# Four units of 512 tokens in flight in a Mamba stage, with one clamp on GpSimd and every engine's work written in a new order

## The chip, the core and the metric

The kernel runs on one core of a Trainium2 chip. The metric is the device time of one execution in microseconds. A core has TensorE (PE in the rows: matmuls, transposes and, as PEld, the loads of their weights), VectorE (DVE), ScalarE (ACT), GpSimd (POOL) and SyncE (SP), which here only issues DMAs. Each engine works through its own list of instructions in order, and the lists meet only in semaphores.

## What is computed

The whole kernel is a two-layer block on 4 sequences of 1024 tokens with 256 features: a Mamba layer, a Fourier layer, attention with relative position bias, and a mixture of experts. The change touches the first two alone, which share one stage:

```python
xz = x @ W_in                       # after a layer norm
xc, z = jnp.split(xz, 2, axis=-1)   # 512 channels each
u = silu(causal_conv4(xc))
dt_raw, B_raw = jnp.split(u @ W_x, 2, axis=-1)   # 16 + 16
dt = jnp.clip(softplus(dt_raw @ W_dt + b_dt), 0.0001, 1.0)
ub = u * (B_raw @ W_Bp)
h = h * (1.0 - dt) + ub             # scan over the tokens
y = (h + D_param * u) * silu(z)
x = x + y @ W_out
x = x + real(ifft(fft(norm(x)) @ w)) + bias   # as one 256x256 matrix
```

## The kernel before

The stage cuts the 4096 tokens into 8 units of 512 tokens (`UNITS_M`); two units make one sequence, and an odd unit takes the state and the last three convolution inputs over from the even one. The 512 channels are four chunks `c` of 128, the partitions; a tile of one chunk is 128 x 512 fp32. The outer loop is over steps. In step `s` unit A = s is projected and convolved, unit B = s-1 is scanned, unit C = s-2 gets its output product, residual and Fourier part, and unit N = s+1 is normalized and transposed ahead. Each engine has this loop written out in its own block, and the calls in it set the order by hand; a call for a unit that doesn't exist is skipped (`live`), so that the first and last steps are thinner. There are UNITS_M + 2 = 10 steps.

The calls that matter, by engine:
- **TensorE**: `turn1`/`turn2` transpose the normalized tokens; `xc_of(A, c)` and `z_of(A, c)` are 6 matmuls each (`split3`, a product of high and low parts, twice); `xp_of` forms `u @ W_x` into `narrow`; `dt_of` and `b_of` go from it to the 512 channels, into two PSUM banks `zb_p` used in turn; `out_of(u, c)` adds chunk c to the output product; `fourier` is 24 matmuls.
- **ScalarE**: `normalize1`/`normalize2`; `high1`/`high2` round a transposed tile to its high part; `own_tap` is the convolution's last tap; `gate_of` is silu of z; `silu_u`; `xp_high`; `dt_exp`; `dt_ln` (softplus as ln(1 + exp)). Silu, exp and ln each bring an ACT_TABLE_LOAD when the one before was another of them.
- **VectorE**: `low1`/`low2` (the low parts), `conv` (three taps for a pair of chunks), `xp_low`, `clamp` of exp to the bounds of dt, `states` (the product `ub`, the scan, and the skip `h + D_param * u`), the product of chunk 3 with its gate, `residual1` with the statistics of the second norm, `residual2`, and `stats1_of` for a later unit.
- **GpSimd**: `norm1`/`norm2` (four tiny operations each), `decay` (1 - dt), `gated` (the product of chunks 0 to 2 with their gates), `fourier_bias`, and `carry` for odd units.

So within one step a unit B goes from `dt_of` over `dt_exp`, `clamp`, `dt_ln`, `decay` and scan to `gated` and the first output products, and `xp_of(A)` with `xp_high` and `xp_low` closes the step. Attention is a block of its own that starts when all engines have left the stage.

Of the kernel before, what the change touches and what calls it, by code (L numbers as in the profile page):

```python
# [85 lines left out]
def mamba_and_fourier(nc, X, bias_rows, sorted_x, a):  # L86
# [6 lines left out]
    with ExitStack() as ctx:  # L93
# [19 lines left out]
        dft = sb("dft", [P, 3, DK, DM])  # L113
        wf = sb("wf", [P, 2, DK, DM])
        at = sb("at", [P, 2, DK, DM])
# [20 lines left out]
        u_all = [sb(f"u{i}", [P, NC_, UT]) for i in range(2)]  # L136
        gate_all = [sb(f"gate{i}", [P, NC_, UT]) for i in range(2)]
        dec = sb("dec", [P, NC_, UT])
        state = sb("state", [P, NC_, UT])
        ub = [sb(f"ub{i}", [P, UT]) for i in range(2)]  # L140
        xp = sb("xp", [P, UT], F32R)
# [82 lines left out]
        STEPS = UNITS_M + 2  # L224
        zb_turns, narrow_turns = [], []
        for s in range(STEPS):
            A, B, C = s, s - 1, s - 2
            zb_turns += [("dt", B, c) for c in range(NC_)]
            zb_turns += [("z", A, 0), ("z", A, 1), ("b", B, 0), ("b", B, 1)]
            zb_turns += [("z", A, 2), ("z", A, 3), ("b", B, 2), ("b", B, 3)]  # L230
            narrow_turns += [("t2", C, 0), ("t2", C, 1), ("f", C, 0), ("f", C, 1), ("w", A, 0)]
# [18 lines left out]
        def _(sp):  # L250
# [23 lines left out]
            sp.dma_start(dft[:], a["dft"]).then_inc(s_wf, 16)  # L274
            sp.dma_start(wf[:], a["wf"]).then_inc(s_wf, 16)
# [15 lines left out]
        def _(pool):  # L291
# [24 lines left out]
            def decay(u):  # L316
                if not live(u):
                    return
                for c in range(NC_):
                    wait_apart(pool, s_pass, s_ln, u * NC_ + c + 1)  # L320
                    nc.gpsimd.tensor_scalar(dec[:, c, :], dec[:, c, :], -1.0, 1.0, ALU.mult, ALU.add).then_inc(s_dec, 1)

            def gated(u, c):
# [4 lines left out]
                gate = gate_all[u % 2]  # L328
# [37 lines left out]
            norm1(1)  # L366
            for s in range(STEPS):
                A, B, C, N = s, s - 1, s - 2, s + 1
                decay(B)
                norm2(C)  # L370
                gated(B, 0)
                gated(B, 1)
                fourier_bias(C)
                norm1(N + 1)
                carry(N)
                gated(B, 2)

        @block.tensor
        def _(pe):
# [25 lines left out]
            def turn1(u):  # L405
                if not live(u):
                    return
                for k in range(DK):

                    xc_free(u - 1, NC_ - DK + k)  # L410
                    pe.wait_ge(s_n1, u * TT + TT)
                    for j in range(TT):
                        last = pe.transpose(xc_p[k][:, j * P:(j + 1) * P],
                                            xn1[u % 2][:, j, k * P:(k + 1) * P], ident[:])
                    last.then_inc(s_t1, 1)

            def turn2(u):
                if not live(u):
                    return
                for k in range(DK):  # L420
                    bank_free(narrow_turns.before(("t2", u, k)))
                    pe.wait_ge(s_n2, u * TT + TT)
                    for j in range(TT):
                        last = pe.transpose(narrow_of("t2", u, k)[:, j * P:(j + 1) * P],
                                            xn2[:, j, k * P:(k + 1) * P], ident[:])
                    last.then_inc(s_t2, 1)
# [19 lines left out]
            def z_of(u, c):  # L446
                if not live(u):
                    return
                if c == 0:
                    pe.wait_ge(s_wl, 2)  # L450
                bank_free(zb_turns.before(("z", u, c)))
                project(zb_of("z", u, c), u, NC_ + c).then_inc(s_z, 1)

            def dt_of(u, c):
# [5 lines left out]
                pe.matmul(zb_of("dt", u, c)[:], w_dt_s[:, c * P:(c + 1) * P], xp[:], start=True,  # L460
                          stop=True).then_inc(s_dt, 1)

            def b_of(u, c):
                if not live(u):
                    return
                bank_free(zb_turns.before(("b", u, c)))
# [1636 lines left out]
```

## Time and profile before

| | |
|---|---|
| median of 3 runs | 2401.16 us (2395.89 to 2402.94) |
| the profiled execution's own time | 2400.59 us |
| its span in the trace | 2398.7 us |
| share of the span busy: PE, DVE, ACT, POOL | 82%, 61%, 53%, 28% |
| granted TensorE clock, mean of the span | 0.915 of full speed |
| the Mamba and Fourier stage in it | 0 to 435.2 us |

A row's time is counted from the start of the span. The shares are means over stages that differ: the change concerns only the first 435 us.

### The profile page before, as it was taken

Reading aid. Unit: us, or ns where it says so; the run is one execution under the profiler, and the core shown is the slowest. Engines: PE = TensorE matmul, PEld = TensorE weight load, DVE = VectorE, ACT = ScalarE, POOL = GpSimd, SP = SyncE. Lnnn points to the kernel's source line nnn. Section 1 sums busy time; section 2 is a strip of 40 time slices with the busy share of each in tenths; the row PEclk is TensorE's granted clock in tenths of the full one; section 3 lists DMA queues with packets and bytes.
Section 4 is the critical chain, followed back from the end, with each engine's and each line's share of the span. In section 5 each row is a group of like instructions: output and inputs, shape, how many; then the busy total and the mean of one; then the engine's idle time right before and its main releaser. Section 6 shows DMA issues by size and latency. Waiting matters only on the chain. (4 is left out here: it accounts for less than half of the span.)

```text
span 2398.7 us, 40746 instructions
## 1 busy us (share of the span) xinstructions
PE 1959.5 (82%) x10708; PEld 1614.4 (67%) x10709; DVE 1472.3 (61%) x3521; ACT 1275.9 (53%) x2914; POOL 673.8 (28%) x868
## 2 busy tenths in 40 slices
PE   6777676469899889989889989889989870899991
PEld 5554554348778777778777778778778740788881
DVE  4665575248777877777877777877777853122222
ACT  4444452147667666667666667667667630333330
POOL 1222232223332332332332333333332315000005
PEclk9888898689999999999999999999999985999996
DMA  8200000032422422422332332332422204333224
GB/s 185 87 1 1 0 1 0 27 93 49 97 71 45 100 69 46 98 71 44 92 72 51 85 79 49 85 80 49 94 69 49 45 4 183 96 107 118 83 87 151
DMA packets 87732, 168.70 MB, mean 70 GB/s; under 512 B 18903, under 2 KB 62712, under 8 KB 86264
## 3 DMA queue, kind: packets, MB, share of 16 engines
q1 hardware_dynamic: 73096, 152.83, 25.5%
q0 software_dynamic: 3072, 8.39, 1.1%
q10 hardware_dynamic: 11376, 5.41, 0.9%
q8 instruction: 65, 1.06, 0.2%
q14 instruction: 123, 1.01, 0.1%
HBM read 134.21 MB, written 21.89 MB: 65 GB/s over the span
## 5 line engine op out<-in xcount | busy, mean ns | idle before, releaser
L1167 POOL TENSOR_SCALAR probs<-probs,recip 128x128 f32<-128x128 f32 (+7 forms) x512 | 381.6, 747 | 946.7 <-DVE recip L1397 946.1
L1305 ACT ACTIVATE probs<-scores,low 128x128 f32<-128x128 f32 (+7 forms) x512 | 381.4, 745 | 141.5 <-DVE low L1392 78.1
L1392 DVE CUSTOM_DVE_ANT_0 scores<-scores,near 128x128 f32<-128x128 f32 (+7 forms) x512 | 390.2, 762 | 20.3 <-PE scores L1220 13.1
L1313 ACT CAST pt_hi<-turned 128x512 fp32r<-128x512 f32 (+2 forms) x640 | 333.0, 520 | 130.0 <-PE turned L1230 119.5
L1402 DVE TENSOR_TENSOR pt_lo<-turned,pt_hi 128x512 fp32r<-128x512 f32 (+2 forms) x640 | 385.1, 607 | 17.8 <-ACT pt_hi L1313 15.3
L1230 PE MATMUL turned<-ident,probs 128*128 128x128 f32 x2304 | 386.5, 277 | 6.7 <-DVE pt_lo L1402 6.4
L1249 PE MATMUL outs<-pt_hi,v 128*128 128x512 f32 (+2 forms) x640 | 286.1, 447 | 86.4 <-DVE o_t L1408 56.7
L1230 PEld LDWEIGHTS turned<-ident,probs 128*128 128x128 f32 x2304 | 287.8, 142 | 60.0 <-DVE pt_lo L1402 18.2
L1219 PE MATMUL scores<-k_hi,q 128*128 128x512 f32 (+2 forms) x768 | 286.8, 373 | 23.1 <-issue 14.7
L1220 PE MATMUL scores<-k_lo,q 128*128 128x512 f32 (+2 forms) x768 | 266.4, 354 | 0.0
L1250 PE MATMUL outs<-pt_lo,v 128*128 128x512 f32 (+2 forms) x640 | 237.2, 371 | 0.0
L1249 PEld LDWEIGHTS outs<-pt_hi,v 128*128 128x128 f32 x640 | 125.3, 196 | 123.6 <-DVE pt_lo L1402 61.9
L1219 PEld LDWEIGHTS scores<-k_hi,q 128*128 128x128 f32 x768 | 149.5, 195 | 64.3 <-ACT probs L1305 24.1
L1790 PEld LDWEIGHTS p_h<-x_t,w 128*128 128x128 f32 x1248 | 144.6, 194 | 30.7 <-ACT x_t L1845 30.6
L1840 ACT ACTIVATE h_t<-p_h,b 128x128 f32<-128x128 f32 x304 | 82.5, 382 | 155.4 <-PE p_h L1790 155.4
L1220 PEld LDWEIGHTS scores<-k_lo,q 128*128 128x128 f32 x768 | 150.5, 196 | 21.1
L1790 PE MATMUL p_h<-x_t,w 128*128 128x128 f32 x1248 | 151.8, 281 | 15.5 <-ACT x_t L1845 15.5
L1279 PE MATMUL misc<-wo,o_t 128*128 128x256 f32 x512 | 130.4, 399 | 25.9 <-DVE X L1428 22.1
L1397 DVE RECIPROCAL recip<-total 128x1 f32<-128x1 f32 x512 | 82.1, 160 | 107.2 <-ACT probs L1305 96.6
L1800 PE MATMUL p_y<-weights,h_t 128*128 x624 | 141.0, 379 | 0.0
L1942 DVE TENSOR_TENSOR y<-p_y,b 128x256 f32<-128x256 f32 x39 | 16.6, 424 | 189.5 <-PE p_y L1800 189.5
L1250 PEld LDWEIGHTS outs<-pt_lo,v 128*128 128x128 f32 x640 | 127.2, 199 | 4.1
(240 smaller groups left out, 3602.0 us busy)
## 6 DMA issues: line engine op xcount, KB each, us to landing
weights<-in_w_moe SPq DMA_DIRECT2D x41, 2048.0 KB
k_hi<-k_hi SPq DMA_DIRECT2D x96, 256.0 KB, 2.9
k_lo<-k_lo SPq DMA_DIRECT2D x96, 256.0 KB, 4.3
w_raw<-in_w_qkv SPq DMA_DIRECT2D x16, 768.0 KB, 4.6
near<-bias_rows SPq DMA_DIRECT2D x64, 128.0 KB, 2.1
q_swap<-q SPq DMA_DIRECT2D x32, 256.0 KB, 4.9
q<-q SPq DMA_DIRECT2D x32, 256.0 KB, 4.2
q<-q_swap SPq DMA_DIRECT2D x32, 256.0 KB, 3.0
```

Source lines behind the costliest of these rows:

```text
L1167: nc.gpsimd.tensor_scalar(rows[:], rows[:], recip[:, n:n + 1], 1.0, ALU.mult, ALU.mult).then_inc(s_nm, 1)
L1219: pe.matmul(scores[n % 2][:, cols], q, K_hi[j][h][:, cols], start=True, stop=False)
L1220: last = pe.matmul(scores[n % 2][:, cols], q, K_lo[j][h][:, cols], start=False, stop=True)
L1230: last = pe.transpose(turned[m % 2][:, r * P:(r + 1) * P], probs[G % 2][r][:, j * P:(j + 1) * P], ident[:])
L1249: pe.matmul(outs[:, out], v, hi[:, cols], start=(j == 0), stop=False)
L1250: pe.matmul(outs[:, out], v, lo[:, cols], start=False, stop=(j == 4 * (G % 2) + 3)).then_inc(s_pv, 1)
L1305: nc.scalar.activation(probs[g][r][:], scores[n % 2][:, 0:width], ACT.Exp, bias=low[:, n:n + 1], scale=-1.0, accum_out=total[:, n:n + 1]). ...
L1313: nc.scalar.copy(hi[:, cols], turned[m % 2][:, out]).then_inc(s_th, 1)
L1392: nc.vector.tensor_tensor_reduce(cols, cols, near[n // NB][:, SEQ - width:], 1.0, 3.0e38, ALU.add, ALU.min, low[:, n:n + 1]).then_inc(s_lo ...
L1402: nc.vector.tensor_tensor(lo[:, cols], turned[m % 2][:, out], hi[:, cols].bitcast(F32), ALU.subtract).then_inc(s_tl, 1)
L1790: last = pe.matmul(p_h[r][:, f, :], w1[r][:, k * DFF + f * P:k * DFF + (f + 1) * P], x_t[r][:, k, :], start=(k == 0), stop=(k == DK - 1))
L1800: last = pe.matmul(p_y[r][:, 0:DM], h_t[r][:, f, :], weights[:, bass.ds(buf * WE + DK * DFF + f * DM, DM)], start=(f == 0), stop=(f == FT ...
```

## The change

There are UNITS_M + 3 = 11 steps, and four roles in each: A = s is projected and convolved, the new D = s-1 goes through `xp_of`, `dt_of`, `dt_exp`, `clamp`, `dt_ln` and `decay`, B = s-2 through `b_of`, the scan, the gate and all of its output product, C = s-3 through the residual and the Fourier part. The buffers that now live longer are doubled or tripled: three `u` and three `gate` tiles (the third `u` lies on the Fourier weights, the third `gate` on the unrounded `w_in`, both done with by then), two `dec`, two `xp`. `clamp` moves from VectorE to GpSimd. The Fourier set-up products move within steps 0 and 1. Calls that handled a pair are split, and all five orders are new. The arithmetic of every unit is the same.

```diff
-        STEPS = UNITS_M + 2
+        STEPS = UNITS_M + 3
...
-            A, B, C = s, s - 1, s - 2
...
+            A, D, B, C = s, s - 1, s - 2, s - 3
+            zb_turns += [("b", B, 0), ("b", B, 1), ("z", A, 0), ("z", A, 1), ("b", B, 2),
+                              ("b", B, 3), ("dt", D, 0), ("dt", D, 1), ("dt", D, 2), ("dt", D, 3),
+                              ("z", A, 2), ("z", A, 3)]
+            narrow_turns += [("w", D, 0), ("t2", C, 0), ("t2", C, 1), ("f", C, 0), ("f", C, 1)]
...
+            def clamp(u, c):
+                wait_apart(pool, s_pass, s_exp, u * NC_ + c + 1)
+                nc.gpsimd.tensor_scalar(dec_all[u % 2][:, c, :], dec_all[u % 2][:, c, :], float(np.expm1(DT_MIN)),
+                                        float(np.expm1(DT_MAX)), ALU.max, ALU.min).then_inc(s_cl, 1)
...
-                decay(B)
-                norm2(C)
+                norm1(N)
                 gated(B, 0)
                 gated(B, 1)
+                norm2(C)
                 fourier_bias(C)
-                norm1(N + 1)
+                gated(B, 2)
+                clamp(D, 0)
+                clamp(D, 1)
+                clamp(D, 2)
+                decay(D, 0)
+                decay(D, 1)
+                clamp(D, 3)
+                decay(D, 2)
                 carry(N)
-                gated(B, 2)
+                decay(D, 3)
```

The new order of a step on the other three engines, as the calls stand in the code (several to a line here):

```text
TensorE   b_of(B,0) b_of(B,1) xc_of(A,0) xc_of(A,1) z_of(A,0) z_of(A,1) xp_of(D) b_of(B,2) b_of(B,3)
          out_of(B,0) out_of(B,1) xc_of(A,2) dt_of(D,0) dt_of(D,1) turn2(C,0) turn2(C,1) xc_of(A,3)
          dt_of(D,2) dt_of(D,3) fourier(C,0) z_of(A,2) fourier(C,1) z_of(A,3) out_of(B,2)
          turn1(N,0) turn1(N,1) out_of(B,3)
ScalarE   own_tap(A,0) own_tap(A,1) gate_of(A,0) gate_of(A,1) normalize1(N) xp_high(D) normalize2(C)
          dt_exp(D,0) own_tap(A,2) high2(C,0) high2(C,1) dt_exp(D,1) own_tap(A,3) dt_exp(D,2) dt_exp(D,3)
          dt_ln(D,0) dt_ln(D,1) gate_of(A,2) high1(N,0) high1(N,1) gate_of(A,3)
          silu_u(A,0) silu_u(A,1) silu_u(A,2) silu_u(A,3) dt_ln(D,2) dt_ln(D,3)
VectorE   residual1(C,0) inputs_of(B,0) scans(B,0) skips(B,0) residual1(C,1) stats2_of(C) conv(A,0)
          inputs_of(B,1) xp_low(D) scans(B,1) low2(C,0) low2(C,1) stats1_of(N+1) skips(B,1)
          conv(A,1) gated(B) residual2(C,0) residual2(C,1) low1(N,0) low1(N,1)
```

In step 0 the first Fourier product stands ahead of `z_of(0, 0)`, in step 1 the second, ahead of `z_of(1, 0)`; before, both were in step 0. How the lists of three engines change in a full step follows in their own rows (`out<-in` by the program's names, then partitions x elements and the count).

GpSimd before, from one unit's `decay` (L321) over `norm2`, two products with the gate (L329), `fourier_bias` (L338) and `norm1` to the third product:

```order
L321 TENSOR_SCALAR dec<-dec 128x512 x4
L308 TENSOR_TENSOR veps<-mv,eps 128x4
L309 TENSOR_TENSOR shift<-mv,minus 128x4
L311 TENSOR_TENSOR rstd<-veps,half 128x4
L313 TENSOR_TENSOR shift<-shift,rstd 128x4
L329 TENSOR_TENSOR gate<-gate,ub 128x512 x2
L338 TENSOR_TENSOR X<-X,f_bias 128x256 x4
```

GpSimd now, the same stretch and the end of the step (L338 is the product with the gate, L347 `fourier_bias`, L322 `clamp`, L329 `decay`):

```order
L338 TENSOR_TENSOR gate<-gate,ub 128x512 x2
L310 TENSOR_TENSOR veps<-mv,eps 128x4
L311 TENSOR_TENSOR shift<-mv,minus 128x4
L313 TENSOR_TENSOR rstd<-veps,half 128x4
L315 TENSOR_TENSOR shift<-shift,rstd 128x4
L347 TENSOR_TENSOR X<-X,f_bias 128x256 x4
L338 TENSOR_TENSOR gate<-gate,ub 128x512
L322 TENSOR_SCALAR dec<-dec 128x512 x3
L329 TENSOR_SCALAR dec<-dec 128x512 x2
L322 TENSOR_SCALAR dec<-dec 128x512
L329 TENSOR_SCALAR dec<-dec 128x512 x2
```

The four decays have gone from the head of the step to its end, behind the third product with the gate, and four clamps stand among them.

ScalarE before, from `xp_high` (L653) to the first two gates of the next step (L639), with `dt_exp` L661, `own_tap` L623, `dt_ln` L667:

```order
L653 CAST xp<-narrow 128x512
L661 ACT_TABLE_LOAD
L661 ACTIVATE dec<-zb_p,b_dt 128x512 x4
L623 ACTIVATE u<-xc_p,conv_w 128x512
L628 COPY tails<-xc_p 128x3
L623 ACTIVATE u<-xc_p,conv_w 128x512
L628 COPY tails<-xc_p 128x3
L667 ACT_TABLE_LOAD
L667 ACTIVATE dec<-dec 128x512 x4
L639 ACT_TABLE_LOAD
L639 ACTIVATE gate<-zb_p 128x512 x2
```

ScalarE now, the last third of a step and the first instruction of the next (`dt_exp` L678, `dt_ln` L684, `gate_of` L656, `high1` L620, `silu_u` L662, `own_tap` L638):

```order
L678 ACTIVATE dec<-zb_p,b_dt 128x512 x2
L684 ACT_TABLE_LOAD
L684 ACTIVATE dec<-dec 128x512 x2
L656 ACT_TABLE_LOAD
L656 ACTIVATE gate<-zb_p 128x512
L620 CAST xt_hi<-xc_p 128x512 x2
L656 ACTIVATE gate<-zb_p 128x512
L662 ACTIVATE u<-u 128x512 x4
L684 ACT_TABLE_LOAD
L684 ACTIVATE dec<-dec 128x512 x2
L638 ACTIVATE u<-xc_p,conv_w 128x512
```

The logarithms are two pairs with the gates, the high parts and the silus between them, each change of function brings its load (five in a step instead of three), and the next unit's first tap stands behind the second pair.

VectorE before, from the last chunk's gate (L818) over `residual2`, `low1`, `xp_low` (L772), `stats1_of` (L720, L724) and the four clamps (L780) to the next convolution:

```order
L818 TENSOR_TENSOR gate<-gate,ub 128x512
L844 TENSOR_TENSOR X<-X,narrow 128x512 x2
L732 TENSOR_TENSOR xt_lo<-xc_p,xt_hi 128x512 x2
L772 TENSOR_TENSOR xp<-narrow,xp 64x512
L720 BN_STATS stats<-X 128x6 x4
L724 BN_AGGR mv<-stats 128x2 x4
L780 TENSOR_SCALAR dec<-dec 128x512 x4
L765 SCALAR_TENSOR_TENSOR u<-xc_p,conv_w,u 128x509 x2
```

VectorE now, from the product `ub` of chunks 2 and 3 (L810) over `xp_low` (L795), two scans (L821), `low2` (L762), `stats1_of` and two skips (L829) to the second half of the convolution:

```order
L810 TENSOR_TENSOR ub<-zb_p,u 128x512 x2
L795 TENSOR_TENSOR xp<-narrow,xp 64x512
L821 SCALAR_TENSOR_TENSOR state<-dec,state,ub 128x512 x2
L762 TENSOR_TENSOR xt_lo<-narrow,xt_hi 128x512 x2
L744 BN_STATS stats<-X 128x6 x4
L748 BN_AGGR mv<-stats 128x2 x4
L829 SCALAR_TENSOR_TENSOR ub<-u,d_par,state 128x512 x2
```

The clamps have left VectorE, `xp_low` is in mid-step between work of another unit, and `low2` of the oldest unit stands ahead of the skips of the scanned one.

## Rows read from the trace of the kernel before

**Rows 1.** Steps: length, busy us (x) of PE, PEld, DVE, ACT, POOL; clock, DMA.

```profile
13.93:51.92 37.99, 31.23 (x117) 23.61 (x118) 18.92 (x39) 18.46 (x34) 1.90 (x6) 0.96 0.91 198
...
198.02:249.00 50.98, 36.39 (x136) 26.20 (x134) 29.11 (x54) 22.27 (x40) 14.08 (x24) 0.83 0.00 0
...
298.70:341.54 42.84, 31.17 (x138) 23.31 (x136) 28.39 (x46) 22.35 (x41) 12.43 (x20) 0.96 0.00 1
...
385.26:435.47 50.21, 28.17 (x120) 23.56 (x120) 24.45 (x45) 12.91 (x22) 15.51 (x23) 0.76 0.00 0
```

**Rows 2.** Who waited for whom from 189 to 239: total us, times, longest.

```profile
DVE dec L780 <- ACT dec L661: 7.5, 1, 7.5
DVE xt_lo L740 <- ACT xt_hi L615: 7.5, 1, 7.5
...
PE out_p L494 <- POOL gate L329: 6.3, 2, 4.3
```

**Rows 3.** Timeline of GpSimd in one step: start, us, instruction, idle time before.

```profile
204.25 2.37 POOL L321 TENSOR_SCALAR dec<-dec 128x512 f32<-128x512 f32 x4 [10.71 <-ACT dec L667]
208.93 0.20 POOL L308 TENSOR_TENSOR veps<-mv,eps 128x4 f32<-128x4 f32 x1 [2.31 <-DVE mv L834]
...
210.32 0.89 POOL L313 TENSOR_TENSOR shift<-shift,rstd 128x4 f32<-128x4 f32 x1
213.18 2.88 POOL L329 TENSOR_TENSOR gate<-gate,ub 128x512 f32<-128x512 f32 x2 [1.98 <-DVE ub L808]
```

**Rows 4.** Timeline of ScalarE in the same step.

```profile
202.12 1.28 ACT L667 ACT_TABLE_LOAD   x1
203.42 2.20 ACT L667 ACTIVATE dec<-dec 128x512 f32<-128x512 f32 x4
...
206.93 1.09 ACT L639 ACTIVATE gate<-zb_p 128x512 f32<-128x512 f32 x2
...
213.58 2.08 ACT L596 ACTIVATE xn<-X,shift,rstd 128x256 f32<-128x256 f32 x4
...
224.55 1.07 ACT L615 CAST xt_hi<-narrow 128x512 fp32r<-128x512 f32 x2
...
240.10 1.26 ACT L661 ACTIVATE dec<-zb_p,b_dt 128x512 f32<-128x512 f32 x2
```

**Rows 5.** Timeline of VectorE in the same step.

```profile
212.31 1.39 DVE L808 SCALAR_TENSOR_TENSOR ub<-u,d_par,state 128x512 f32<-128x512 f32 x2
213.61 4.02 DVE L765 SCALAR_TENSOR_TENSOR u<-xc_p,conv_w,u 128x509 f32<-128x509 f32 x6
225.16 1.29 DVE L740 TENSOR_TENSOR xt_lo<-narrow,xt_hi 128x512 fp32r<-128x512 f32 x2 [7.53 <-ACT xt_hi L615]
...
231.42 0.69 DVE L818 TENSOR_TENSOR gate<-gate,ub 128x512 f32<-128x512 f32 x1
...
239.54 1.41 DVE L720 BATCH_NORM_STATS2 stats<-X 128x6 f32<-128x256 f32 x4
...
241.28 0.73 DVE L780 TENSOR_SCALAR dec<-dec 128x512 f32<-128x512 f32 x2
```

**Rows 6.** Timeline, GpSimd and VectorE at the last chunks' products with the gate.

```profile
331.13 1.34 POOL L329 TENSOR_TENSOR gate<-gate,ub 128x512 f32<-128x512 f32 x1 [11.05 <-DVE ub L808]
331.45 1.57 DVE L818 TENSOR_TENSOR gate<-gate,ub 128x512 f32<-128x512 f32 x1
```

**Rows 7.** Timeline of the stage's edges: step 0, the last unit's `xp_of`, the end.

```profile
40.66 4.16 PE L534 MATMUL out_p<-dft,at 128*128 128x256 f32 x16
44.66 3.60 PE L476 MATMUL narrow<-u,w_x 128*128 128x512 f32 x8
...
377.28 6.57 PE L476 MATMUL narrow<-u,w_x 128*128 128x512 f32 x8 [3.93 <-DVE X L844]
...
434.50 0.69 DVE L844 TENSOR_TENSOR X<-X,narrow 128x512 f32<-128x512 f32 x1 [1.84 <-PE narrow L59]
...
435.47 0.10 POOL L1146 MEMSET half<- 128x8 f32 x1 [8.57 <-POOLq L93]
```

More of the change, by code:

```diff
@@ L560, in _ @@
                     fourier_at()
+                if s == 1:
+                    pe.wait_ge(s_ws, 16 * 8)
+                    fourier_matrix()
+                z_of(A, 0)
+                z_of(A, 1)
+                xp_of(D)
+                b_of(B, 2)
+                b_of(B, 3)
                 out_of(B, 0)
                 out_of(B, 1)
-                turn2(C)
+                xc_of(A, 2)
+                dt_of(D, 0)
+                dt_of(D, 1)
+                turn2(C, 0)
+                turn2(C, 1)
+                xc_of(A, 3)
+                dt_of(D, 2)
+                dt_of(D, 3)
+                fourier(C, 0)
                 z_of(A, 2)
+                fourier(C, 1)
                 z_of(A, 3)
-                b_of(B, 2)
-                b_of(B, 3)
-                fourier(C)
-                turn1(N)
-                if s == 0:
-                    pe.wait_ge(s_ws, 16 * 8)
-                    fourier_matrix()
-                xp_of(A)
+                out_of(B, 2)
+                turn1(N, 0)
+                turn1(N, 1)
+                out_of(B, 3)
         @block.scalar
@@ L674, in _ @@
                     normalize1(0)
-                    high1(0)
+                    high1(0, 0)
+                    high1(0, 1)
             for s in range(STEPS):
-                A, B, C, N = s, s - 1, s - 2, s + 1
-                for c in range(NC_):
-                    dt_exp(B, c)
+                A, D, B, C, N = s, s - 1, s - 2, s - 3, s + 1
                 if s == 0:
@@ L683, in _ @@
                 own_tap(A, 1)
-                for c in range(NC_):
-                    dt_ln(B, c)
-                gate_of(A, 0)
-                gate_of(A, 1)
-                silu_u(A, 0)
-                silu_u(A, 1)
-                own_tap(A, 2)
-                own_tap(A, 3)
                 if s == 0:
@@ L855, in _ @@
                 if part == 0:
-                    low1(0)
+                    low1(0, 0)
+                    low1(0, 1)
             stats1_of(1)
             for s in range(STEPS):
-                A, B, C, N = s, s - 1, s - 2, s + 1
-                if s == 1:
+                A, D, B, C, N = s, s - 1, s - 2, s - 3, s + 1
+                if s == 2:
                     dve.wait_ge(s_ws, 16 * 8)
-                clamp(B)
+                residual1(C, 0)
+                inputs_of(B, 0)
+                scans(B, 0)
+                skips(B, 0)
+                residual1(C, 1)
+                stats2_of(C)
                 conv(A, 0)
-                residual1(C)
-                states(B, 0)
-                conv(A, 1)
                 if s == 0:
@@ L872, in _ @@
                                                     ALU.subtract).then_inc(s_wl, 1)
[L873 to L878 removed]
+                if s == 1:
                     dve.wait_ge(s_wh, 7)
@@ L881, in _ @@
                                             fm_hi[:].bitcast(F32), ALU.subtract).then_inc(s_wl, 1)
-                xp_low(A)
-                stats1_of(N + 1)
+                inputs_of(B, 1)
+                xp_low(D)
+                scans(B, 1)
+                low2(C, 0)
+                low2(C, 1)
+                stats1_of(N + 1)
+                skips(B, 1)
+                conv(A, 1)
+                gated(B)
+                residual2(C, 0)
+                residual2(C, 1)
+                low1(N, 0)
+                low1(N, 1)
 NPAIR = NH // 2
```

276 lines of the change are left out of this document (136 added, 140 removed).

## The prediction, made before the changed kernel was run

> **What bounds it now.** I first looked where the changed code lies in the span: it is a stage of its own, whose last instruction ends at 434.50 + 0.69 = 435.2 us, and attention's first one starts at 435.47 [rows 7]. Nothing of attention overlaps it, so whatever the stage loses, the kernel loses. Then I cut the stage into steps. A full step takes 51.0 us, and in it PE is busy 36.4, DVE 29.1, ACT 22.3 and POOL 14.1 us [rows 1]: no engine is full, so the step is bound by waits. The totals of waits in one step name them [rows 2]: DVE stands 7.5 us for the exponential and 7.5 us for a high part, PE 6.3 us for products with the gate from POOL. All three are links of one chain: `xp_of`, `xp_high`, `xp_low`, `dt_of`, exp, clamp, ln, decay, scan, gate, output product. One unit goes through all of it between the end of one step and the middle of the next, and too little other work stands beside it in the lists. The second thing is the clock of PE: 0.83 of full speed over that step, hence a mixture of 1.2 and 2.4 GHz, and 0.96 in the shorter step from 298.70 to 341.54, where PE does the same work in 31.2 us [rows 1]. PE waits less there.
>
> **What the change does to a full step.** It spreads that chain over three steps (D, B, C), so that the result of one link is used a step later and each engine always has another unit's work. If the waits go, the step is as long as the longest of what can't overlap. I worked that out for three rings, each of which closes after one step.
>
> VectorE. Its 29.1 us lose four clamps, 0.73 us for two [rows 5], so 1.5: 27.6 us are left. In the new list I find one wait: `low2` stands ahead of `stats1_of` and the skips and needs `high2`, which on ACT comes behind `normalize2`, a table load, an exponential and a tap; laid out against the scans in front of it, it is late. Laid out by hand from these rows, POOL's last decay begins about 4.5 us into the step, and the first high part is ready 0.6 + 2.3 + 2.9 + 2.3 + 2.1 + 1.3 + 1.3 + 0.55 us after that (the pieces are those of the next paragraph), at 17.9; VectorE gets there at 0.5 + 27.6 - 11.8 = 16.3, where 11.8 is what follows in its list: low parts 1.3, statistics 1.75, skips 1.4, half a convolution 4.0, a product 0.7, residuals 1.3 (taken as low parts), low parts 1.3 [rows 5]. So 1.5 us of waiting, and 29.1 in all.
>
> GpSimd and ScalarE. Here the change adds waits. The clamps stand on POOL behind the third product with the gate; behind them on POOL are the decays and the next step's `norm1`, two gates and `norm2`; on ACT behind `dt_ln`, which waits for them, are the load for silu, a gate, `high1` (for which the next unit's projection waits), four silus, the second pair of logarithms and the next unit's taps. Going round once: on POOL the last decay 0.6 (2.37 for four), `norm1` taken as long as `norm2`, 210.32 + 0.89 - 208.93 = 2.3, two products 2.9, `norm2` 2.3, together 8.1 [rows 3]; on ACT `normalize2` 2.1, load 1.3, exponential and tap 0.65 each, two high parts 1.1, together 5.8 [rows 4]; on DVE one low part 0.65, statistics 241.28 - 239.54 = 1.75, one skip 0.7, together 3.1 [rows 5]; on POOL a product 1.45 and two clamps, 2.65; on ACT a logarithm 0.55, load 1.3, gate 0.55, high parts 1.1, gate 0.55, four silus 2.2 (each as a gate), load 1.3, two logarithms 1.1, together 8.65 [rows 4]. Sum 28.3, and with six changes of engine at 0.1 to 0.2 us about 29. The clamp on POOL isn't in the trace. From below it costs what it did on DVE, 0.37; from above the product with two inputs, 1.45. I take the decay, 0.6, the same kind of operation on the same tile [rows 3]; the ends move the ring by -0.5 and +1.7.
>
> TensorE. Its work is the same but for the place of things. At the clock of 0.96 it is 31.2 us with what little waiting a busy matmul hides, at 0.83 it is 36.4 [rows 1]. In the new list PE waits for little: `b_of` uses an `xp` of the step before, the `gated` products are made while `xp_of` runs. So I take the clock near full, and 29 to 31 us.
>
> Three rings of 29.1, 29 and 29 to 31 that share four engines won't all run unhindered: a delay in one is handed to the others. I take **32 us for a full step**, and 29 to 38 as its bounds: the lower end is the rings alone, the upper end PE at the clock it has now (36.4) with 1.5 us of waits.
>
> The loads of ScalarE's tables speak against the change: five in a step instead of three, 1.28 us each, and the next instruction begins 1.30 us after the load does [rows 4]. The two more are in the sums above. The Trainium skill ("ScalarE: Activation LUTs", section on what ACT_TABLE_LOAD costs) puts a switch at about 2.66 us with a drain behind the load; by it the second ring's three loads cost 4.1 us more, the ring takes 33 and I would say 2291 us. The trace doesn't show that drain: 1.30 us after the load starts, the logarithm runs.
>
> **The edges.** Step 0 runs from 13.9 to 51.9 us [rows 1]. Of its 38.0 us two things leave: the second Fourier product, 44.66 - 40.66 = 4.0, and everything from `xp_of` on, 51.92 - 44.66 = 7.3 [rows 7]. 26.7 are left. Step 1 gets that product and one unit's D, without the first Fourier product: I take 27. Step 2 has no C: a full step less two residual sums and two low parts (1.3 us each pair, as the low parts of rows 5; three such pairs, 3.9) and one set of statistics (1.75), 32 - 5.7 = 26. At the end there are three steps without A. Before, the last unit needs 435.2 - 377.3 = 58 us from its `xp_of` to the end [rows 7]; the links are the same, and the clamps now stand behind the sixth unit's product with the gate, two changes of engine and a product more: I take 62 for steps 8 to 10.
>
> **Sum.** 13.9 + 26.7 + 27 + 26 + 5 x 32 + 62 = 315.6 us for the stage against 435.2, so -120. The profiled execution took 2400.59 us (span 2398.7), 0.6 below the median of 2401.16, a difference that doesn't matter here: 2400.6 - 120 = **2280 us**. By the same sum each microsecond of the full step is 6 us of the kernel (five full steps and step 2).
>
> **Rivals.**
> - *The rings alone* (full step 29, chance 0.10): no hindrance, PE at full clock. 2280 - 18 = 2262.
> - *TensorE's clock stays* (0.15): if PE's remaining short waits keep the granted clock at 0.83, its work is 36.4 us, the step 38, and PE is the bound. 2280 + 36 = 2316. For it: the clock is below 0.9 in two of the four steps shown, and lowest, 0.76, where PE is busy least, 28.2 of 50.2 us [rows 1]. Against: 0.96 where PE is busy 31.2 of 42.8 us, and in a step of 32 us that share would be above nine tenths.
> - *GpSimd in VectorE's way* (0.13): with a product on POOL from 331.13 to 332.47, DVE's own product took 1.57 us instead of 0.69 [rows 5, 6]: it ended 0.55 us after the other. Per step DVE has nine operations with two inputs from SBUF (four scans, four skips, one product), and POOL is busy 14.1 + 2.4 of 32 us instead of 51. If half of them lose those 0.88 us, the step takes 4 us more: 2280 + 24 = 2304. Against: the scans and skips stand where POOL mostly waits for them. The Trainium skill ("GPSIMD Engine Reference", Specifications) says that GpSimd's way to SBUF is shared with VectorE, for instructions with two SBUF inputs; by that rule the move of the clamp may take more from VectorE than the 1.5 us that it frees, and the time would be this rival's 2304. On these two rows the trace agrees.
> - *The loads with a drain* (0.05): 2291, as above.
> - *The change does nothing* (0.02): the stage would have to be covered by something else. Against: attention starts 0.3 us after it. 2400.
> - *Slower* (0.03): the second ring doesn't overlap with the unit's own work. The place is the end of ACT's step, where the next unit's taps stand behind two logarithms that wait for POOL's clamps; if the convolution then starts only when the ring has closed, VectorE's 29.1 us follow the 29 instead of lying beside them: a full step of 58.1. It decides from 32 + 120 / 6 = 52 us on, and gives 2280 + 6 x 26.1 = 2437. Against: of VectorE's list only `conv` needs those taps, and two residuals, the statistics, two products, scans and skips stand in front of it.
>
> **How the numbers follow.** My forecast holds from a full step of 29.5 to 35 and has 0.52. 0.3% (7 us) is about what a measurement of this kernel can tell from no change. All cases but the last two give faster: 0.95; same 0.02; slower 0.03. The range has to reach to the rings alone with edges a few microseconds shorter (2252), and to the clock's rival with a little (2322); what is outside is the last two cases and the far ends, less than 0.2.
>
> **What would show it.** Right: full steps of about 32 us, PE's clock above 0.93 and its busy share above 0.85 in them; DVE's wait for the exponential gone; 38 table loads instead of 24 in the stage, none followed by idle time; clamps on POOL of about 0.6 us; the stage ending near 315 us and attention as long as before. Wrong, in the clock: PE busy 36 us a step at 0.83. Wrong, in the port: skips of VectorE longer than 0.7 us wherever POOL is busy. Wrong, in the ring: taps of the next unit waiting behind logarithms while VectorE idles ahead of `conv`. Wrong, in the edges: step 0 or the tail longer by more than 10 us.

## The result, and the profile after

Measured: 2274.72 us median of 4 runs (2268.83 to 2279.11) against 2402.05 us (2395.89 to 2407.32) of the kernel before beside it, a ratio of 0.9469 (95% interval 0.9438 to 0.9501). The forecast was 2280 us. The profiled execution took 2274.72 us, 125.9 less than the one before.

The first view to read is again the table of steps, cut where TensorE begins a step: length, busy us of PE, PEld, DVE, ACT, POOL, clock, DMA. Steps 0, 1, 2, four full ones (A, D, B and C all live), step 7 (without N), step 8, and steps 9 and 10 together:

```profile
14.02:39.87 25.85, 21.48 (x88) 16.97 (x89) 16.94 (x35) 12.12 (x25) 3.92 (x13) 1.00 0.90 244
39.87:62.62 22.75, 21.28 (x85) 14.93 (x85) 11.71 (x26) 16.70 (x27) 6.96 (x5) 1.00 0.90 116
62.62:91.05 28.43, 26.54 (x105) 19.91 (x105) 22.25 (x36) 22.02 (x38) 15.97 (x16) 0.94 0.48 166
91.05:122.54 31.49, 29.69 (x138) 22.34 (x137) 29.91 (x54) 24.07 (x39) 23.47 (x28) 1.00 0.00 1
...
184.70:215.93 31.23, 29.66 (x140) 22.79 (x139) 27.16 (x43) 26.05 (x47) 22.79 (x27) 1.00 0.01 2
215.93:244.43 28.50, 28.09 (x131) 21.55 (x129) 27.89 (x47) 21.69 (x34) 19.88 (x23) 1.00 0.00 1
244.43:266.83 22.40, 18.65 (x81) 13.82 (x81) 18.20 (x29) 14.10 (x22) 17.96 (x18) 0.92 0.00 0
266.83:307.71 40.88, 22.25 (x102) 18.42 (x100) 23.51 (x41) 8.29 (x15) 21.64 (x26) 0.71 0.00 0
```

The stage's last instruction and attention's first, in the timeline of VectorE and of GpSimd (start, us):

```profile
307.02 0.69 DVE L867 TENSOR_TENSOR X<-X,narrow 128x512 f32<-128x512 f32 x1 [1.87 <-PE narrow L59]
```

```profile
307.99 0.10 POOL L1178 MEMSET half<- 128x8 f32 x1 [8.67 <-POOLq L93]
```

Attention starts at 307.99 instead of 435.47 us [rows 7]: the stage gave 127.5 us, and what follows it took 2274.72 - 307.99 = 1966.7 us against 2400.59 - 435.47 = 1965.1. A full step takes 31.2 us where one took 51.0 [rows 1]. TensorE's part of that is 36.4 us of work at a clock of 0.83, now 29.3 at 1.00: 7 us come from the clock. The rest, 13 us, is idle time of TensorE, 14.6 us a step before and under 2 now.

The next views cover four full steps, counted from one step's first residual sum to the fourth next. The busy times in them:

```profile
92.31:216.75 124.44, 117.34 (x545) 89.45 (x545) 114.76 (x201) 97.79 (x161) 90.33 (x103) 1.00 0.00 1
```

Who waits in them (total us, times, longest):

```profile
PE zb_p L471 <- ACT dec L678: 2.7, 4, 1.0
PE zb_p L479 <- ACT gate L656: 2.6, 3, 1.0
...
DVE xt_lo L755 <- ACT xt_hi L620: 7.4, 4, 2.5
DVE xt_lo L762 <- ACT xt_hi L628: 0.7, 2, 0.4
...
ACT dec L684 <- POOL dec L322: 18.2, 8, 3.7
```

VectorE's 7.5 us for the exponential are gone, as are TensorE's 6.3 for the gate's product [rows 2]. New is ScalarE's `dt_ln` (L684), which waits 4.6 us a step for the clamp (L322) on GpSimd. What the clamp costs is the surprise of the profile. All instructions on `dec`, min/median/max in ns:

```profile
L322 POOL TENSOR_SCALAR dec<-dec x32: 1916/1918/2698, 55.4 to 270.7; 128x512 f32<-128x512 f32 x32
L684 ACT ACTIVATE dec<-dec x32: 613/630/635, 59.4 to 273.4; 128x512 f32<-128x512 f32 x32
L329 POOL TENSOR_SCALAR dec<-dec x32: 618/622/1058, 61.4 to 274.3; 128x512 f32<-128x512 f32 x32
```

The clamp and the decay (L329) are the same kind of instruction on the same tile, and the clamp takes three times as long.

### The profile page after: what moved, and what is told of

The parts are those of the page before. It is cut to its first block and busy times, and to the rows that moved or that the text cites. A ratio compares the mean times of both kernels' runs of the same rounds, so it can differ in the third digit from the quotient of the medians.

```text
span 2272.9 us, 40834 instructions
## 1 busy us (share of the span) xinstructions
PE 1916.3 (84%) x10708; PEld 1588.8 (70%) x10709; DVE 1464.4 (64%) x3489; ACT 1291.9 (57%) x2927; POOL 746.4 (33%) x900
## 5 line engine op out<-in xcount | busy, mean ns | idle before, releaser
L1281 PEld LDWEIGHTS outs<-pt_hi,v 128*128 128x128 f32 x640 | 126.0, 197 | 125.8 <-DVE pt_lo L1434 60.8
L2011 POOL DMA_INDIRECT back<-sorted_y,dest_row x32 | 30.3, 947 | 325.9 <-DMA sorted_y<-y 316.5
```

Source lines behind the costliest of these rows:

```text
L1281: pe.matmul(outs[:, out], v, hi[:, cols], start=(j == 0), stop=False)
```

## Experiments

Below, "stage end" is the start of attention's first instruction in the profiled execution, and "full step" the mean of four, from the first residual sum of step 3 to that of step 7. They are the sharper measure for a few microseconds: what follows the stage is the same code in all kernels and took 1960 to 1972 us in all profiled executions, one of each kernel, but one (1951). In the changed kernel the full step so measured is (216.75 - 92.31) / 4 = 31.1 us and the stage end 308.0. Theory A said at first: the gain is the spreading of the chain, and TensorE now sets the step. Its rivals are named with each run. The code cuts are shortened: `...` and several calls in one line stand for what the kernels write out.

**Four units, the clamp on VectorE.**

```diff
-                clamp(D, 0) ... clamp(D, 3)      # GpSimd
+                skips(B, 1); clamp(D, 0); conv(A, 1); clamp(D, 1); clamp(D, 2); clamp(D, 3); gated(B)   # VectorE
```

> The four-unit order with the clamp of dt back on VectorE (the first one behind the skips of the second pair, the other three behind the second half of the convolution). Theory A (the gain comes from spreading one unit's chain over four steps, and the full step of 31.2 us is now TensorE's: 29.5 busy and about 1.6 of waits for ScalarE's gate): VectorE gains 4 x 0.37 = 1.5 us of work and loses some contention, so it comes to 29 to 30 us a step, still under TensorE; full step 30.5 to 32, 2270 to 2282 us, equal to the changed kernel within 0.4%. Rival B (taking the clamp from VectorE is part of the gain, as VectorE is the tightest ring): full step 33 or more, over 2290 us.

2280.48 us, ratio 0.9484 (0.9465 to 0.9503); stage end 309.5, full step 31.4 us. The four steps in one row:

```profile
93.04:218.65 125.61, 117.15 (x545) 89.53 (x545) 120.90 (x218) 97.76 (x161) 60.71 (x86) 1.00 0.00 1
```

So the four-unit order without the clamp's move brings all but 1.5 us of the stage's gain, as theory A has it, and rival B is out. The run doesn't separate the fourth unit from the new orders that came with it. VectorE is busy 30.2 of 31.4 us here, 96% of the step, against 28.7 of 31.1 in the changed kernel. The clamps still hold up the logarithms, the second of them behind half a convolution in VectorE's list:

```profile
ACT dec L673 <- DVE dec L825: 19.5, 8, 5.0
```

**Three units, the clamp on GpSimd.** The four clamps stand ahead of the four decays in GpSimd's list.

```diff
-                clamp(B)          # VectorE
+                clamp(B)          # GpSimd, ahead of decay(B)
```

> The kernel before with its three units in flight, and only the clamp moved from VectorE to GpSimd, four clamps ahead of the four decays: the second part of the change alone. Theory A: slower than before, since the clamp stands in the one chain that sets the step, and four of 1.92 us in a row take about 6.2 us longer than four of 0.37; full steps of 55 to 58 instead of 51, 2430 to 2460 us. Rival B (relieving VectorE is worth something by itself): the same as before or faster, 2390 to 2402 us.

2402.86 us, ratio 0.9990 (0.9975 to 1.0005); stage end 442.4, 7 us later, full steps of 49.9, 49.9 and 52.0 us against 51.2, 50.7 and 52.4 between the same sums before. Theory A's 2430 to 2460 was wrong. VectorE's waits in the window of [rows 2]:

```profile
DVE u L774 <- ACT tails L637: 10.5, 2, 9.8
DVE xt_lo L749 <- ACT xt_hi L624: 7.5, 1, 7.5
```

The 7.5 us for the exponential are gone as a name, and 9.8 us for the convolution's tap stand in their place. Theory A had taken the clamp for a link without slack, but in the old order GpSimd waited 10.7 us for the logarithms [rows 3], and it now clamps in that time.

**Three units, one wait taken away.** `out_of(C, 2)`, which waited for a gate's product between two `dt_of`, goes behind them.

```diff
                 dt_of(B, 1)
-                out_of(C, 2)
                 dt_of(B, 2)
                 dt_of(B, 3)
+                out_of(C, 2)
```

> The kernel before, with three units in flight, and one product moved: the third output product of the older unit stands behind all four dt products on TensorE, not between the second and the third, where it waited 4.3 us for GpSimd's gate and with it the last two exponentials and VectorE's clamp (7.5 us each). Theory A (three units leave too little work beside the chain, so a wait removed at one place comes back at another): full steps 49 to 51 us, stage end 425 to 436 us. Rival I (the old order had single waits that could have been taken away without a fourth unit): full steps 45 to 47 us, stage end 395 to 410 us.

2407.5 us, ratio 1.0004 (0.9991 to 1.0018); stage end 440.7, steps of 48.9, 50.4 and 49.7 us. The waits in the same window:

```profile
PE out_p L494 <- POOL gate L329: 6.4, 2, 3.6
...
DVE u L765 <- ACT tails L628: 8.9, 2, 8.3
...
DVE dec L780 <- ACT dec L661: 0.2, 1, 0.2
```

The wait for the exponential fell from 7.5 to 0.2 us, TensorE's for the product stayed at 6.4, and VectorE stands 8.3 us for a tap instead. The wait that was taken away here came back elsewhere; a later step even lost (the fifth took 50.4 us, before 43.7). Theory A holds in the step; its stage end of 425 to 436 was missed by 5 us, on the other side from rival I's 395 to 410. It is one order among many: a kernel with all five lists written anew for three units wasn't run.

**A cheap operation in the clamp's place.**

```diff
-                nc.gpsimd.tensor_scalar(tile, tile, lo, hi, ALU.max, ALU.min)
+                nc.gpsimd.tensor_scalar(tile, tile, 0.01, 0.0, ALU.mult, ALU.add)
```

> The changed kernel with each clamp on GpSimd replaced by a product with 0.01 and a sum with 0, the same kind of operation as the decay; the clamp is left out. It should take about 0.62 us in place of 1.92, so GpSimd loses 5.2 us a step and nothing else changes. Theory A (TensorE sets the step): only the waits of TensorE for the gate behind the logarithms can go, 1.0 to 1.6 us a step; full step 29.6 to 30.4, 2266 to 2271 us. Rival C (the ring over the slow clamps, the logarithms, the gate and the high part sets the step): the two clamps in it lose 2.6 us, the step falls to 28.6 or less, below 2260 us.

2266.17 us, ratio 0.9428 (0.9407 to 0.9449); stage end 297.0, full step 29.6 us. The kernel leaves out the clamp. The operation takes 0.62 us, and ScalarE's wait for it falls from 18.2 to 7.0 us in four steps:

```profile
90.33:208.84 118.51, 115.64 (x547) 89.61 (x545) 114.58 (x201) 98.44 (x161) 70.11 (x102) 1.00 0.00 1
```

The step is at the edge of theory A's range, above rival C's, and so is the kernel's time, but that doesn't tell them apart yet: with the clamp cheap TensorE is busy 28.9 of 29.6 us and little is left to gain.

**Less work for TensorE.**

```diff
+                    if col >= NC_:                             # the gate's half
+                        ...                                    # 2 products
+                        continue
                     last = split3(pe, out[:], ...)             # 3 products
```

> The changed kernel with the third product (low part of the weights with the high part of the input) left out of the four projections to the gate: 8 matmuls of 0.23 us fewer a step, TensorE loses 1.9 us, no other engine loses work. Theory A (TensorE sets the step): full step 29.4 to 29.8, 2260 to 2266 us. Rival C (the ring over the clamps sets it): full step 30.8 or more, 2270 us or more.

Stage end 307.6, full step 31.1 us, both as in the changed kernel, with 6.4 us less of TensorE's work in four steps:

```profile
92.02:216.40 124.38, 110.98 (x513) 83.30 (x513) 114.71 (x201) 97.79 (x161) 90.27 (x103) 1.00 0.00 1
```

Theory A falls here: TensorE doesn't set the changed kernel's step. The whole kernel took 2264.19 us, ratio 0.9412 (0.9395 to 0.9429), where theory A wanted it, but not for its reason: the stage gave nothing, and the gain lies in attention, whose code is the same (1951.0 us behind the stage in the profiled execution of 2258.57). Why attention ran faster in this build is open.

**Twice the clamp.**

```diff
+                for n in range(2):
+                    ...
                     nc.gpsimd.tensor_scalar(tile, tile, lo, hi, ALU.max, ALU.min)
```

> The changed kernel with every clamp made twice on GpSimd: 4 x 1.92 = 7.7 us more work there a step, 30 us of 31.2 in all. Theory C (the ring clamp, logarithm, gate and high part on ScalarE, low part on VectorE, next projection sets the step, and the first two clamps stand in it): full step 31.1 + 3.8 = 35 us, stage end near 307.7 + 6 x 3.8 + 4 = 334 us. Theory A (TensorE and VectorE set it, with the clamps beside them): below 32.5 us, stage end below 318 us.

2321.37 us in one run; stage end 355.3, full step 36.4 us:

```profile
101.54:247.29 145.75, 123.94 (x545) 95.58 (x545) 113.63 (x202) 97.91 (x161) 124.86 (x119) 0.92 0.00 1
```

Theory C's sign, and more than its size: 5.3 us a step, 2.8 clamps' worth instead of 2, and a stage end 21 us beyond its 334. ScalarE waited 42.9 us for clamps in these four steps, and GpSimd was busy 31.2 of 36.4 us. Of the 1.5 us a step above two clamps, the rows put most at `low2`, where VectorE now waits 1.6 us a step instead of 0.2:

```profile
DVE xt_lo L766 <- ACT xt_hi L632: 6.3, 4, 1.9
```

A likely reason, which no run tests by itself, is that the later clamps, doubled too, hold up GpSimd's share of the next step, on which these high parts depend.

**What of the clamp is slow.** The four chunks get four forms; two chunks are clamped on one side only.

```diff
+                if c == 0:   tensor_scalar(tile, tile, lo, hi, ALU.max, ALU.min)     # L326
+                elif c == 1: tensor_scalar(tile, tile, hi, lo, ALU.min, ALU.add)     # L328
+                elif c == 2: tensor_scalar(tile, tile, lo, 0.01, ALU.max, ALU.mult)  # L330
+                else:        tensor_scalar(tile, tile, lo, None, ALU.max)            # L332
+                             tensor_scalar(tile, tile, hi, None, ALU.min)            # L334
```

> The changed kernel with the four clamps of each unit in four forms on the same tile: the first chunk max then min as now; the second min then a sum; the third max then a product with 0.01; the fourth as two instructions, a max alone and a min alone. Two of the chunks are clamped on one side only. Theory P (on GpSimd a comparison against a constant is the slow part, each by itself): first 1.92 us, second and third about 1.27 us (half of 1.92 and half of the 0.62 of a product with a sum), fourth 2 x 0.96 us or more. Rival Q (what sets the price is that the form is not the product with a sum; any other form is slow): second and third 1.9 us as the first, fourth 2 x 1 to 1.9 us. Rival S (the clamps are slow because VectorE works beside them): all forms alike near 1.9 us where VectorE is busy, and 0.6 us where it is not.

```profile
L326 POOL TENSOR_SCALAR dec<-dec x8: 1927/1930/2247, 54.5 to 262.3; 128x512 f32<-128x512 f32 x8
L328 POOL TENSOR_SCALAR dec<-dec x8: 1929/1931/1940, 56.5 to 264.6; 128x512 f32<-128x512 f32 x8
L330 POOL TENSOR_SCALAR dec<-dec x8: 1930/1934/2368, 58.6 to 266.6; 128x512 f32<-128x512 f32 x8
L332 POOL TENSOR_SCALAR dec<-dec x8: 1493/1494/2276, 61.9 to 269.9; 128x512 f32<-128x512 f32 x8
L334 POOL TENSOR_SCALAR dec<-dec x8: 1490/1493/1535, 63.4 to 272.3; 128x512 f32<-128x512 f32 x8
```

Rival Q: each of the three pairs with a comparison takes 1.93 us, a comparison alone 1.49, and a product with a sum 0.62. It is the form, not the second comparison, and not VectorE beside it: minimum and median agree. The one run took 2272.34 us. Its fourth chunk costs 1.1 us more than a clamp, and the full step (31.2 us) and the stage end (308.1) are those of the changed kernel: what binds isn't in the fourth clamp.

**The first two clamps earlier.** In the changed kernel GpSimd stood idle 3.6 us ahead of its third product with the gate, and the clamps came behind it; two of them go into the gap.

```profile
177.09 1.69 POOL L338 TENSOR_TENSOR gate<-gate,ub 128x512 f32<-128x512 f32 x1 [3.63 <-DVE ub L829]
178.87 6.37 POOL L322 TENSOR_SCALAR dec<-dec 128x512 f32<-128x512 f32 x3
```

```diff
+                clamp(D, 0)
+                clamp(D, 1)
                 gated(B, 2)
-                clamp(D, 0)
-                clamp(D, 1)
                 clamp(D, 2)
```

> The changed kernel with the first two clamps on GpSimd ahead of the third product with the gate, where GpSimd stood idle for 3.6 us waiting for VectorE's skip; nothing else is moved. Theory C (the ring over the clamps sets the step): the logarithms no longer wait 3.4 and 1.4 us, and the step falls to that of the kernel with cheap clamps, 29.5 to 30.2 us; stage end 297 to 302 us, a time 6 to 11 us below the changed kernel's. Theory A: the step stays at 31 us, stage end 306 us or more.

2265.72 us, ratio 0.9415 (0.9392 to 0.9437); stage end 301.0, full step 29.7 us. The timeline of ScalarE in a step of the changed kernel, and then of this one:

```profile
176.09 1.28 ACT L684 ACT_TABLE_LOAD   x1
180.83 0.63 ACT L684 ACTIVATE dec<-dec 128x512 f32<-128x512 f32 x1 [3.45 <-POOL dec L322]
182.82 0.63 ACT L684 ACTIVATE dec<-dec 128x512 f32<-128x512 f32 x1 [1.37 <-POOL dec L322]
...
185.26 1.07 ACT L620 CAST xt_hi<-xc_p 128x512 fp32r<-128x512 f32 x2
```

```profile
170.69 1.28 ACT L684 ACT_TABLE_LOAD   x1
171.99 1.15 ACT L684 ACTIVATE dec<-dec 128x512 f32<-128x512 f32 x2
...
177.58 1.24 ACT L620 CAST xt_hi<-xc_p 128x512 fp32r<-128x512 f32 x2 [2.52 <-PE xc_p L426]
```

In the first, the logarithms stand 3.45 and 1.37 us for clamps and the high part follows them late. In the second they run straight behind the load, and the high part waits for TensorE's transpose. Theory C is shown, by the same work in another order. This is the fastest kernel of the study with all of the work in it.

VectorE's rows in the changed kernel give the rest of the ring, from one unit's low parts (L755) over `low2` (L762) and the skip that the product on GpSimd waits for (L829) to the next unit's low parts:

```profile
154.05 1.29 DVE L755 TENSOR_TENSOR xt_lo<-xc_p,xt_hi 128x512 fp32r<-128x512 f32 x2 [2.51 <-ACT xt_hi L620]
...
173.30 1.29 DVE L762 TENSOR_TENSOR xt_lo<-narrow,xt_hi 128x512 fp32r<-128x512 f32 x2 [0.36 <-ACT xt_hi L628]
...
176.23 1.38 DVE L829 SCALAR_TENSOR_TENSOR ub<-u,d_par,state 128x512 f32<-128x512 f32 x2
...
185.88 1.29 DVE L755 TENSOR_TENSOR xt_lo<-xc_p,xt_hi 128x512 fp32r<-128x512 f32 x2 [1.21 <-ACT xt_hi L620]
```

One turn takes 185.88 - 154.05 = 31.8 us, by these rows and those of GpSimd and ScalarE above: 23.0 in VectorE's list until GpSimd's product can start at 177.09, 5.7 for that product and two clamps until the second logarithm at 182.82, and 3.1 on ScalarE to the low parts.

**The logarithms last.** All four stand behind the last silu. On GpSimd (not shown) the first clamp goes ahead of the third product with the gate, the other three follow it, and the decays come behind all four.

```diff
+                silu_u(A, 0); silu_u(A, 1); gate_of(A, 2); gate_of(A, 3); high1(N, 0); high1(N, 1)
+                silu_u(A, 2); silu_u(A, 3); dt_ln(D, 0) ... dt_ln(D, 3)
```

> The changed kernel with all four logarithms on ScalarE behind the last silu of the step (in place of two ahead of the third gate and two at the end), which saves one change of table and its way back, two loads of 1.28 us a step less one, and with the four clamps in a row on GpSimd, the first ahead of the third product with the gate. Theory C: the high parts for the next projection wait for no clamp any more; the step is set by TensorE and VectorE, 29 to 29.8 us, stage end 295 to 300 us, 8 to 13 us below the changed kernel. Rival D (the decays now come too late for the next step's scans): VectorE waits 1 to 3 us for the first decay in each step, the step stays at 31 us or more, stage end 306 us or more.

2270.89 us, ratio 0.9440 (0.9418 to 0.9462); stage end 310.7, full step 31.2 us. Two of the waits in four steps, and the row of these steps:

```profile
PE zb_p L471 <- DVE xp L795: 3.2, 4, 0.9
...
DVE state L821 <- POOL dec L329: 3.4, 4, 1.2
```

```profile
93.47:218.27 124.80, 117.50 (x547) 89.11 (x545) 117.90 (x201) 93.08 (x157) 97.12 (x107) 1.00 0.00 1
```

Rival D, by its step and stage end: ScalarE is busy 1.2 us less a step (93.1 against 97.8 us in four), but the scans now wait for decays (0.85 us a step, a little under D's 1 to 3), the `dt` products wait for VectorE's `xp`, and VectorE's own work is 0.8 us a step more. Which of these weighs most wasn't tested.

**What sets the step once the clamps are out of the way.** To the kernel with the two early clamps: the TensorE edit from above, and, in a second kernel, a tap less for VectorE.

```diff
-                for k in range(NCONV - 1):
+                for k in (0, 2):
```

> The kernel with the first two clamps ahead of the third product with the gate (full steps of 29.7 us on average), and as before the third product of the projections to the gate left out: TensorE loses 8 matmuls, 1.9 us a step. Theory E (with the clamps out of the way TensorE, 28.75 us busy of 29.7, sets the step): full steps of 28.0 to 28.8 us, where VectorE's 28.6 is next. Theory F (VectorE or a ring through it sets it): 29.3 us or more, as the changed kernel's step did not move when the same matmuls were left out.

> The same kernel with the second of the three later taps of the convolution left out: VectorE loses four operations, 2.7 us a step, and nothing is taken from TensorE. Theory E (TensorE sets the step): 29.2 us or more. Theory F (VectorE or a ring through it): 28.8 us or less, TensorE's busy time being the next bound.

The four steps of the kernel with the two early clamps, then those of the two edits:

```profile
90.91:209.60 118.69, 115.01 (x547) 89.72 (x545) 114.54 (x201) 98.14 (x161) 92.16 (x103) 1.00 0.00 1
```

```profile
91.90:208.78 116.88, 109.04 (x515) 83.42 (x513) 113.77 (x202) 98.17 (x161) 94.26 (x103) 1.00 0.00 1
```

```profile
90.59:206.49 115.90, 113.30 (x547) 90.16 (x545) 105.18 (x186) 97.75 (x161) 94.19 (x103) 1.00 0.00 1
```

Full steps of 29.2 and 29.0 us, one run each (2261.79 and 2259.27 us): neither theory. Taking 1.5 us a step from TensorE brought 0.5, taking 2.3 from VectorE 0.7, and each time the other engine was left busy over 97% of the step. The two look balanced, and relieving one of them brings about 0.3 of what it loses. Both at once wasn't run.

**The last three steps in another order.** On top of the early clamps.

```diff
+                if not live(A):      # TensorE: ahead of the Fourier products
+                    out_of(B, 2); out_of(B, 3)
...
+                if not live(A):      # VectorE: ahead of low2
+                    skips(B, 1); gated(B)
...
+                last_clamp(D)        # VectorE, the last unit's four clamps, behind low2
```

> The kernel with the first two clamps ahead of the third product with the gate, and the last three steps reordered, where no new unit comes in: the skips and VectorE's product with the gate ahead of the low parts, the last two output products ahead of the Fourier products, and the last unit's four clamps on VectorE. From its rows the second residual chain of step 9 starts 284.4 and the stage ends 301.0; the skips stand 3.6 us behind two low parts that wait, and one gate product 2.5 us behind two clamps. Theory G (these waits are in the chain of the tail): stage end 293 to 297 us. Rival H (the tail is set by the loads, normalisations and GpSimd's small steps of the residual half): stage end 299 us or more. Full steps unchanged, 29.7 us.

2274.24 us, ratio 0.9458 (0.9438 to 0.9478); stage end 305.2, 4.2 us later than without the edit. VectorE's timeline in step 9 shows why:

```profile
279.18 1.28 DVE L767 TENSOR_TENSOR xt_lo<-narrow,xt_hi 128x512 fp32r<-128x512 f32 x2
286.29 0.69 DVE L880 TENSOR_TENSOR X<-X,narrow 128x512 f32<-128x512 f32 x1 [5.83 <-PE narrow L59]
287.69 0.69 DVE L880 TENSOR_TENSOR X<-X,narrow 128x512 f32<-128x512 f32 x1 [0.71 <-PE narrow L59]
288.29 1.28 DVE L859 TENSOR_TENSOR X<-X,out_p 128x512 f32<-128x512 f32 x2
```

The skips came earlier, but `residual2` of the older unit (L880) stands ahead of `residual1` (L859) in VectorE's list, and its Fourier products now come behind the output products on TensorE. It waits 5.8 us, and the tail's chain behind it. The stage end lies in rival H's range, but for this new wait and not for H's reason, so theory G isn't decided. Moving the residuals with the products wasn't tried, nor was the edit without the clamps on VectorE.

## Why the prediction was right, and where it was not

**The sum.** The stage was forecast at 315.6 us and ends at 307.7 us, 7.9 less; behind it 2.6 us came back, 2274.72 - 307.71 = 1967.0 for a forecast of 2280 - 315.6 = 1964.4. So 2274.7 instead of 2280. Term by term: step 0, 25.9 for 26.7; step 1, 22.8 for 27; step 2, 28.4 for 26; the five steps taken as full, 153.4 for 160 (four of 31.2 and step 7, which has no next unit, of 28.5); the tail 63.3 for 62. The largest miss of a single step is step 1, 4.2 us; the next is step 7, 3.5, counted as a full one. Step 2 and the tail ran over, by 2.4 and 1.3, so some of the misses cancel.

**The mechanism.** Spreading the chain over a fourth unit, in the orders written for it, is what brings the gain: without the clamp's move it gives the stage 126.0 us (435.5 to 309.5), while that move with three units costs 7. How much of it a new order without a fourth unit would bring stays open; one moved product brought nothing. TensorE's term was right, 29.3 us at a clock of 1.00 for a forecast of 29 to 31, so the rival of the lower clock is out. Its idle time fell and its clock rose, as forecast, and TensorE is busy 0.94 of the step.

**The clamp's price failed.** 0.6 us was taken from the decay's row, with 1.45 as the upper bound; it is 1.92, above the bound. The nearest row was the same kind of instruction on the same tile, and the forms show that this wasn't enough: the pair of operations in it sets the price.

**The reason for 32 us failed, its size did not.** The prediction gave three rings of 29, 29 and 29 to 31 and added 3 us because they would hinder one another. The second ring, with its two clamps at the measured price, is 29 + 2 x (1.92 - 0.6) = 31.6 us, next to the 31.1 measured, without any hindrance. The runs show a ring through those clamps: twice the clamp lengthens the step by 5.3 us, two clamps out of its way shorten it by 1.4, less work for TensorE does nothing. But only the second half of it, from the skip over the product, the clamps and the logarithm, is the prediction's. The first half was laid over decays, norms and high parts to `low2`, and those come almost in time (0.36 us of waiting in the turn shown, 0.7 in four steps); the ring that binds runs through VectorE's own list, 23.0 of 31.8 us, and closes at `low1`. That its length comes out near the prediction's sum is luck. So is the step's: the price was too low, and the surcharge was for a hindrance that is 0.7 us where it can be seen (29.7 with the clamps out of the way, for rings of about 29).

**VectorE's wait failed in its place.** 1.5 us a step were put at `low2`; it is 0.7 us in four steps. VectorE waits at `low1` instead, 7.4 us in four, where the ring closes: the high part stands behind the logarithms. Its work, forecast 27.6, is 114.76 / 4 = 28.7 us. Theory A of this study, a bound by TensorE, fell to the same ring.

**How the step before was read.** The prediction called VectorE's wait for the exponential and TensorE's for the gate links of the one chain that binds. The chain was the right thing to spread, but a wait in the list isn't a term that can be taken off: with three units the 7.5 us went, twice, by two different edits, and 8 to 10 us for a tap came in their place.

**Smaller points.** 37 table loads in the stage for a forecast of 38 (24 before), 15, 14 and 8 by line. No drain shows behind them: 27 of the 37 are followed by an instruction that waits for nothing, and it begins 1.29 or 1.30 us after the load does, as the prediction had read from one row. The Trainium skill ("ScalarE: Activation LUTs", What ACT_TABLE_LOAD costs) puts a switch at 2.66 us, 1.38 of them a drain; the loads measured 1.283 us here. The prediction's 2291 us for that rival didn't follow from its ring of 33 us: at 6 us of the kernel for each of the step it gives 2286. The rival of GpSimd in VectorE's way was too dear: 1.1 us a step and not 4. In four steps the two kinds of scan took 1.43 and 1.32 us on the mean, against 1.27 and 1.20 before, and the skips 0.86 against 0.73; for a step's four scans and four skips that is the 1.1. Skips took 717/743/1097 ns (min/median/max) against 722/733/747 before, so some are hit, most not. The clamps don't add to that: with 20 us less of their work in four steps (90.3 to 70.1) VectorE is busy 114.6 instead of 114.8 us. The Trainium skill ("GPSIMD Engine Reference", Specifications) names VectorE instructions with two SBUF inputs as those that contend. The skips and scans are such instructions, and the longer ones fit it; what the sharing costs is less than the prediction had made of it.

## What to carry to other kernels

Where no engine is full and the waits belong to one unit's chain, look at another unit in flight before single waits: here it was worth 126 us with its orders, and the one wait taken away nothing. What it can bring is bounded by the fullest engine at its full clock. Price a moved operation by a row with the same operations in it, not only the same instruction and tile, and put it into the ring that it joins. When a ring is laid out by hand, follow each engine's own list as well as the hand-overs: here the list was the longer way. After such a change look in the new list for an engine that idles just ahead of work that others wait for: two clamps put into such a hole brought another 7 us of the stage.

## What was not expected of the hardware

- On GpSimd a `tensor_scalar` on 128 x 512 fp32 took 0.62 us as a product with a sum, 1.92 to 1.93 us in the three pairs with a comparison that were run, and 1.49 us as one comparison alone. On VectorE the clamp took 0.42 us.
- The same attention code took from 1471 to 1490 us (first instruction to the last reciprocal) in the fourteen kernels here, one execution of each, which differ only in the stage ahead; without one of them the least is 1479. Differences of some 10 us between whole kernels say little here, and the cause is open.
